# Second pair's search moved to other steps of the experts block, with counts behind the down products and low rows at the head of a step

**Profiler page.** How to read it: one execution, slowest core, us unless ns; L and a number is a source line. 1 busy time by engine, 2 the same in 40 slices (tenths; PEclk the granted TensorE clock), 3 DMA queues, 4 the chain that set the end, 5 groups by cost and what they waited for, 6 DMA issues and landing times. The chain is left out here.

```text
span 1818.6 us, 29431 instructions
## 1 busy us (share of the span) xinstructions
PE 1529.8 (84%) x10384; PEld 1093.4 (60%) x10384; DVE 1221.5 (67%) x3774; ACT 826.5 (45%) x1572; POOL 492.1 (27%) x453
## 2 busy tenths in 40 slices
PE   4268889999984889998899888988865888999997
PEld 2157778888873434454345444543344777888886
DVE  6756666567643877768877777786765666656762
ACT  2135445556531255544554345434514544555652
POOL 2014243444432012101211121112111424344552
PEclk9579999999996698898899889987877999999999
DMA  2814444465423243432343233323004444535552
GB/s 93 281 48 111 100 110 118 108 162 139 107 30 78 59 97 75 87 65 90 82 82 70 89 78 74 77 73 74 1 24 164 112 99 109 128 74 135 140 117 24
DMA packets 103184, 172.04 MB, mean 95 GB/s; under 512 B 11200, under 2 KB 83776, under 8 KB 99904
## 3 DMA queue, kind: packets, MB, share of 16 engines
q1 hardware_dynamic: 78464, 136.08, 27.3%
q0 software_dynamic: 24576, 34.10, 11.2%
HBM read 123.48 MB, written 50.59 MB: 96 GB/s over the span
## 5 line engine op out<-in xcount | busy, mean ns | idle before, releaser
L1680 ACT ACTIVATE expo_a<-bankB_a 128x1024 f32<-128x1024 f32 (+3 forms) x384 | 299.1, 810 | 310.3 <-PE bankB_a L1607 307.7
L974 DVE TENSOR_TENSOR h_lo<-act_f,h_hi 128x512 fp32r<-128x512 f32 x256 | 176.8, 690 | 295.7 <-ACT h_hi L934 295.4
L932 ACT ACTIVATE act_f<-up 128x512 f32<-128x512 f32 x256 | 153.3, 599 | 388.1 <-PE up L838 388.1
L1590 PE MATMUL bankA_a<-sk_a,sq_a 63*128 63x512 f32 (+3 forms) x768 | 252.8, 459 | 63.1 <-DVE first_top_a L1767 22.8
L855 PE MATMUL down<-w_hi,h_hi 128*128 128x256 f32 x1024 | 301.5, 294 | 0.0
L855 PE MATMUL down<-w_lo,h_hi 128*128 128x256 f32 x1024 | 292.6, 286 | 0.0
L855 PE MATMUL down<-w_hi,h_lo 128*128 128x256 f32 x1024 | 292.5, 286 | 0.0
L1590 PEld LDWEIGHTS bankA_a<-sk_a,sq_a 63*128 63x128 f32 x768 | 119.9, 207 | 248.3 <-DVE first_top_a L1767 102.1
L1515 POOL TENSOR_SCALAR_AFFINE_SELECT expo_a<-expo_a 128x512 f32<-128x512 f32 x128 | 82.0, 643 | 540.8 <-ACT expo_a L1680 540.8
L838 PE MATMUL up<-xs_hi,w_hi 128*128 128x512 f32 x512 | 207.0, 404 | 2.8 <-DVE xs_lo L952 2.8
L838 PE MATMUL up<-xs_lo,w_hi 128*128 128x512 f32 x512 | 205.4, 401 | 0.0
(11 more groups left out here) (193 smaller groups left out, 2347.8 us busy)
## 6 DMA issues: line engine op xcount, KB each, us to landing
w_in<-in_L_ffn_w_dram SPq DMA_DIRECT2D x60, 1024.0 KB, 5.9
table<-row_n SPq DMA_DIRECT2D x8, 1056.0 KB, 5.6
row_n<-x SPq DMA_DIRECT2D x8, 1024.0 KB, 10.0
sq_a<-q_rows SPq DMA_DIRECT2D x32, 256.0 KB, 5.3
sk_a<-k_rows SPq DMA_DIRECT2D x32, 256.0 KB, 7.4
xin<-in_L_attn_x_dram SPq DMA_DIRECT2D x4, 1024.0 KB, 9.4
q_rows<-qk_hi_a SPq DMA_DIRECT2D x16, 256.0 KB
q_rows<-qk_lo_a SPq DMA_DIRECT2D x16, 256.0 KB
```

Of the source, the lines that this page charges most:

```text
L932: act.activation(act_f[:, j % 2, :], up[:, j % 2, :], ACT.Gelu)
L974: dve.tensor_tensor(h_lo[:, k % HR, :], act_f[:, j % 2, :], h_hi[:, k % HR, :].bitcast(F32), ALU.subtract).then_inc(h_ready, 1)
L1590: pe.matmul(bankA[:, k, 0:k1 - k0], sq[rows, slot(g, b), h % 2, qt * P:(qt + 1) * P], sk[rows, slot(g, b), h % 2, k0:k1], start=True, stop ...
L1680: ringB.emptied(act.activation(ex[:, i % NX, p:G:2, 0:HALF - cols(i)], bankB[:, p, :, 0:HALF - cols(i)], ACT.Exp, scale=SCALE))
```

**Starting point.**

| what | before |
|---|---|
| median of 3 runs | 1817.58 us (1815.73 to 1824.1) |
| the profiled execution's own time | 1820.33 us |
| its span in the profile | 1818.6 us |
| mean granted TensorE clock | 0.896 |
| TensorE products busy | 1529.8 us (84%) |
| VectorE busy | 1221.5 us (67%) |
| ScalarE busy | 826.5 us (45%) |
| GpSimd busy | 492.1 us (27%) |

**Task.**

```python
def ffn(x, gate_w, w1, w2):                    # B=4, T=1024, C=256, H=1024, E=8, cap=256
    scores = jnp.einsum('BTC,CE->BTE', x, gate_w)
    probs = jax.nn.softmax(scores, axis=-1)
    top_p, top_idx = jax.lax.top_k(jnp.transpose(probs, (0, 2, 1)), cap)
    xin = jnp.take_along_axis(x[:, None, :, :], top_idx[..., None], axis=2)
    h = jax.nn.gelu(jnp.einsum('BElC,ECH->BElH', xin, w1), approximate=False)
    y = jnp.einsum('BElH,EHC->BElC', h, w2) * top_p[..., None]
    return jnp.zeros((B, T, C), x.dtype).at[b_idx, top_idx].add(y)

x = x + 0.5 * ffn(layernorm(x), gate_w, w1, w2)
x = x + attention(layernorm(x), W1, b1, Wp, bp)    # causal, 16 heads of 16
x = x + 0.5 * ffn(layernorm(x), gate_w, w1, w2)
```

**Modification.** Rounds move from steps 1, 3, 5 to 1, 4, 6, and hots keep to the steps 0, 2, 3, 5. On TensorE counts, ties and rank come behind the step's list, turn and down products. Rows are converted ahead of rounds and weight pieces on VectorE and ahead of weight pieces on ScalarE. The power for the attention's norm is taken on GpSimd two units later, between the gather and the add.

```diff
--- before.py
+++ after.py
@@ -657,17 +657,17 @@
     AHEAD = 2
     HOTS, LISTS = {}, {}
     for v in range(AHEAD, U):
-        for j, span in enumerate([(0, 3), (3, 6), (6, 9), (9, 12), (12, 14), (14, 16)]):
+        for j, span in ((0, (0, 5)), (2, (5, 7)), (3, (7, 12)), (5, (12, 16))):
             HOTS[v - AHEAD, j] = (v,) + span
         LISTS[v - AHEAD, J - 1] = v
     TURN_AT = 5
 
     DOWNS = [[(1, 6)], [(1, 7)], [], [(0, 0)], [(0, 1)], [(0, 2)], [(0, 3), (0, 4)], [(0, 5)]]
 
-    ROUNDS = {(n // 3, 1 + 2 * (n % 3)): n for n in range(DIGITS)}
+    ROUNDS = {(n // 3, (1, 4, 6)[n % 3]): n for n in range(DIGITS)}
     COUNTS = {(u, j - 1): n for (u, j), n in ROUNDS.items()}
     DONE = DIGITS // 3
-    TIES, FILL, RANK, PLACE = ((DONE, j) for j in range(4))
+    TIES, FILL, RANK, PLACE = ((DONE, j) for j in (0, 1, 3, 4))
     FIRST_W1, FIRST_W2 = 5, 10
     SPLIT, STATS, NORM = E + 3, E + 4, E + 6
 
@@ -802,12 +802,12 @@
             for u in range(U):
                 if u + 1 < U:
                     gather(u + 1)
+                if entry is not None and u == STATS + 2:
+                    gate_rstd(entry.moments, pool, 0, c.power)
                 if u == 1 and copied is not None:
                     pool.wait_ge(c.acc_init, 16)
                 if u:
                     add(u - 1)
-                if entry is not None and u == STATS:
-                    gate_rstd(entry.moments, pool, 0, c.power)
             add(U - 1)
             pool.wait_ge(added[U % 2], dma_total(U - 2))
             if entry is None:
@@ -871,14 +871,6 @@
             for u in range(U):
                 for j in range(J):
                     multiply_up(u, j)
-                    if (u, j) in COUNTS:
-                        pe.wait_ge(r.index_ready, AHEAD + u)
-                        route_count(r, pe, 1, COUNTS[u, j], at).then_inc(r.counted, 1)
-                    if (u, j) == TIES:
-                        pe.wait_ge(r.index_ready, AHEAD + u)
-                        route_ties(r, pe, 1, at).then_inc(r.counted, 1)
-                    if (u, j) == RANK:
-                        route_rank(r, pe, 1, at).then_inc(r.counted, 1)
                     if (u, j) in LISTS:
                         if u <= DONE:
                             pe.wait_ge(r.tried, r.STAGES + (r.STAGES if u == DONE else 3 * (u + 1) + 1))
@@ -888,6 +880,14 @@
                     for before, k in DOWNS[j]:
                         if u >= before:
                             multiply_down(u - before, k)
+                    if (u, j) in COUNTS:
+                        pe.wait_ge(r.index_ready, AHEAD + u)
+                        route_count(r, pe, 1, COUNTS[u, j], at).then_inc(r.counted, 1)
+                    if (u, j) == TIES:
+                        pe.wait_ge(r.index_ready, AHEAD + u)
+                        route_ties(r, pe, 1, at).then_inc(r.counted, 1)
+                    if (u, j) == RANK:
+                        route_rank(r, pe, 1, at).then_inc(r.counted, 1)
             multiply_down(U - 1, J - 2)
             multiply_down(U - 1, J - 1)
 
@@ -932,10 +932,10 @@
                     act.activation(act_f[:, j % 2, :], up[:, j % 2, :], ACT.Gelu)
                     wait_hidden_free(k)
                     up_ring.emptied(act.activation(h_hi[:, k % HR, :], up[:, j % 2, :], ACT.Gelu))
+                    if u + 1 < U and j in (TURN_AT, TURN_AT + 1):
+                        rows_hi(u + 1, j - TURN_AT)
                     for n, w, m in PIECES.get((u, j), []):
                         weight_hi(n, w, m)
-                    if u + 1 < U and j in (TURN_AT, TURN_AT + 1):
-                        rows_hi(u + 1, j - TURN_AT)
                     if entry is not None and u == SPLIT:
                         entry_weight_hi(entry, act, j)
 
@@ -1019,6 +1019,10 @@
             for u in range(U):
                 for j in range(J):
                     hidden_lo(u, j)
+                    if u + 1 < U and j in (TURN_AT, TURN_AT + 1):
+                        rows_lo(u + 1, j - TURN_AT)
+                        if j > TURN_AT:
+                            gains(u + 1)
                     if j == 1 and u:
                         scale(u - 1)
                     if (u, j) in ROUNDS:
@@ -1043,10 +1047,6 @@
                     if (u, j) in LISTS:
                         dve.wait_ge(r.listed, LISTS[u, j] - listed_first + 1)
                         route_index(r, dve, LISTS[u, j], UNITS[LISTS[u, j]], at)
-                    if u + 1 < U and j in (TURN_AT, TURN_AT + 1):
-                        rows_lo(u + 1, j - TURN_AT)
-                        if j > TURN_AT:
-                            gains(u + 1)
                     if entry is not None:
                         if u == SPLIT + 1:
                             entry_weight_lo(entry, dve, j)
```

**Estimate beforehand.** TensorE was taken to set the pace in the search units, though not full. Waits 48 us, plus 3 for the power, less 2 for the norm's stall and 8 for VectorE, gave 41 us: 1776 us, 1763 to 1795 in 8 of 10 cases.

**After the run.** The kernel now needs 3.7% less time.

The changed kernel took 1749.36 us (1742.76 to 1756.83, four runs), the kernel before 1816.65 us (1809.87 to 1824.1) beside it: ratio 0.963, 95% interval 0.9576 to 0.9684. The forecast was 1776 us, 1763 to 1795; the gain is 67 us where 41 were forecast. The profiled execution took 1749.59 us, its span is 1747.8 us, 70.8 us less than before; that is more than the 67 us because the profiled execution of the kernel before was 3.7 us over its median.

What follows compares the result with a forecast made beforehand.

Steps and rivals of the forecast that it cites:

- Most of the difference is waiting: TensorE in the six search units per experts block: about 31 us against 24 us without search, mostly waits; 48 us should go.
- The reason given: In search units, counts behind down products and rounds' new steps give VectorE four products of 1.4 us or more, not two or three.
- The rows at the head of the step free the turn's bank: rows_lo moves from behind round, weight pieces and hots to its step's head, so the second turn finds its bank free.
- The power on GpSimd, two units later: At the norm: no gather held back, 3.4 us gained; VectorE stands some 5 us behind four gathers, perhaps giving 2 us back.
- I give back about 0.7 us in each of eleven units, 8 us: VectorE's 21.1 us of work squeezed into search units of about 26 us, over 80% busy, costs 8 us in all.
- The way to the other side: Hots and scale delay VectorE; step 3's count and step 7's list wait 3 us each: 1828 us; slower by over 0.5%: 0.03.

**Why the prediction was wrong in size and right in kind.**

The kernel became 67 us faster (1749.36 us for 1816.65) where 41 us were forecast. The waits that were to go did go. Two terms of the sum failed: 8 us were given back for a fuller VectorE, and nothing came back; and the half-speed clock stretches beside the waits, 13.6 us, were put at nothing. Some 8.6 us more around the waits were left out as well.

In what follows, tries are the trial masks that VectorE makes and TensorE counts, a round is VectorE's work on one digit of the search, and xs_lo are the low rows, which VectorE must have taken from the bank `turn` before the next turn can start.

The main cause is the rounds' new steps. In the kernel before, the round of step 1 stood on VectorE behind the hidden part and 1.65 us of scale, and TensorE came to its count right after the next up product and waited 2.0 us (start us, us, instruction; two rows of VectorE, one of TensorE):

```profile
1447.39 1.65 DVE L984 TENSOR_SCALAR y_last<-down,gain 128x256 f32<-128x256 f32 x4
...
1449.73 0.56 DVE L482 TENSOR_TENSOR tries<-prob,trial 128x384 bf16<-128x384 f32 x1
```

```profile
1450.44 0.36 PE L567 MATMUL spare<-tries,ones 128*128 128x48 bf16 x8 [2.00 <-DVE tries L482]
```

The round of step 5, with weight pieces and hots, stood ahead of the low rows, and the second turn waited 1.84 us. VectorE's timeline of step 5 in the kernel before, with ScalarE's high rows ahead of it and TensorE's turn after it:

```profile
1461.45 0.60 ACT L901 ACTIVATE xs_hi<-turn 128x512 fp32r<-128x512 f32 x1
```

```profile
1461.60 0.26 DVE L505 TENSOR_SCALAR kept<-spare,digit_f 128x48 f32<-128x48 f32 x1
...
1463.18 0.75 DVE L968 TENSOR_TENSOR w_lo<-w_in,w_hi 128x256 fp32r<-128x256 f32 x2
1463.85 0.41 DVE L602 TENSOR_SCALAR hot<-slot,place 128x128 f16<-128x128 f16 x2
1464.18 0.68 DVE L952 TENSOR_TENSOR xs_lo<-turn,xs_hi 128x512 fp32r<-128x512 f32 x1
```

```profile
1464.92 0.66 PE L824 MATMUL turn<-ident,rows 128*128 128x128 f32 x4 [1.84 <-DVE xs_lo L952]
```

Moving the rounds from steps 1, 3, 5 to 1, 4, 6 (with ties and ranks) puts the count of the round of step 1 two up products behind it, in step 3, and takes the round out of step 5. That alone gave 1777.05 us beside 1818.77 (ratio 0.976). It struck both waits: those for tries within the blocks fell from 22.0 to 14.0 us, those for xs_lo, over the whole run, from 27.3 to 10.5 us, and the half-speed stretches in the search units went from eight to none.

The Trainium skill's page "PSUM — Partial Sum Buffer", section "Engine vs sequencer instructions", says that VectorE's queue is strictly first in, first out and that TensorE's matmuls start and complete in program order. The trace agrees: in the rows above the low rows start the moment the hots are through, at 1464.18 us, though ScalarE had ended the high rows that they need at 1462.05 us (1461.45 + 0.60), and no product of TensorE goes ahead of the turn that waits.

Step by step:

- "Most of the difference is waiting", and the waits for xs_lo, tries and fits nearly all go, 48 us. Right. From the starts of the two blocks to their ends they fell by 11.6 + 10.8 + 1.6 us and by 10.6 + 11.2 + 1.6 us, 47.4 us.
- The reason given: counts go behind the down products, and rounds in new steps put more products between a round and its count. The part on the steps is right, the part on the counts half right. The counts' new place gave nothing alone (1812.0 us beside 1814.83), since the long wait was in step 2, which has no down product. It gave 10 us at the end: with the counts put back ahead of the down products the changed kernel took 1759.41 us, as the counts of steps 3 and 5 again waited about 0.6 and 0.5 us.
- The rows at the head of the step free the turn's bank. Right: alone they gave 1785.37 us beside 1814.83 and left waits for xs_lo only at the starts.
- The power on GpSimd, two units later: 3.4 us gained, 2 us given back behind a stall of 5 us. Right in each term: the wait for gathered rows went, VectorE stood 5.1 us, a down product waited 2.2 us. With the power put back, in a single execution, the two units took 1.1 us more.
- "I give back about 0.7 us in each of eleven units, 8 us", because VectorE would be over 80% busy. This step failed: it is 81% busy in the four units measured, and TensorE never waits there. The code's rings (two banks for the up products, five hidden parts) let VectorE be late and catch up; that this is the reason was not tried. The worry was not empty, only early: with 3 us more work per search unit, in steps without a round, the kernel took 1760.56 us, 11 us more, at 87%, and its search units 26.1 us for 24.9.
- What the sum left out: the clock. This step failed too. The row of the kernel before on which the prediction built showed a clock of 0.94 for a search stretch beside 1.00 for a later one. Eight stretches of 3.4 us at half speed cost 13.6 us, and none was left when the long waits had gone. Left out as well was what surrounds each wait: some 8.6 us more that no row calls a wait. It is what remains of the 70.8 us between the spans after 47.4 us of these waits, 1.2 us for the wait for gathered rows less that for y_last, and 13.6 us of clock. A part of it stands in the units without search, 23.9 us each instead of 24.1 to 24.4. Another part is busy time: at full clock in both, the same four units had TensorE busy for 101.1 us with only the rounds moved and for 100.2 us in the changed kernel. The cause of this rest stays open.
- The way to the other side, that hots and scale would make the count of step 3 and the list of step 7 wait 3 us each, did not come about: neither waits at all after the change.

So the 41 us forecast, 8 us that were not given back, 13.6 us of clock and about 8.6 us around the waits, less 0.6 us of waits (47.4 for 48), make the 71 us of the spans.

**What to carry to other kernels.**

When side work rides on a pipeline of in-order queues, first move the step in which it is made, counting how much work stands between maker and taker on the taker's engine; a later place inside the taker's step pays only where that step has work to go behind. Waits of two kinds in one unit can hide each other: with the rounds and hots already moved, putting the counts behind took away 10.7 us of waits for tries and lengthened those for xs_lo from 14.4 to 26.3 us, and the last 10 us came only when both causes were gone. And where the granted clock of the stretch is under 1, look for what the clock costs beside the waits: here it was 13.6 us on top of 47.4.

**What the runs showed of the hardware.**

In the search units of the kernel before, a unit of about 30 us had one wait of 2.0 us and one of 1.84 us, and eight stretches of 3.4 us at half clock came. With only the counts put behind the down products both waits stayed, and ten came. With only the rows put ahead, one wait of 2.0 us per unit stayed, and five came, one in the first block and four in the second; so the same pattern of waits does not always bring one. In all seven kernels with the rounds moved, the waits within the search units were 1.2 us or less, and none came. This is one profiled execution of each kernel: waits and stretches went together, and no run changed the waits and held the rest.
